# Weighting and adding the second half of y: one VectorE operation per column, in place of GpSimd's weighted copies

## The edit

GpSimd's weighted copies of half 1 are gone, with their semaphore, and so is the split of the `banded` calls around them. VectorE's one add per group of four columns becomes four `scalar_tensor_tensor` operations, each `(half 1 column * weight) + half 0 column`, with the weight as a per-partition scalar.

```diff
@@ GpSimd
             pool.memset(c1_sb[:, 3 * CH:], 0.0).then_inc(c1_padded, 1)
-            for n in range(BANDS_EARLY):
-                banded(n // 3, n % 3)
-
-            for g in range(NG):
-                pool.wait_ge(ld[f"y{g * YL // NG}"], 16 * TOP)
-                at = slice(g * GW, (g + 1) * GW)
-                pool.tensor_tensor(y_sb[:, 1, at, :], y_sb[:, 1, at, :], tw[:, 1, at].unsqueeze(2).to_broadcast([P, GW, C]),
-                                   ALU.mult).then_inc(y1_scaled, 1)
-            for n in range(BANDS_EARLY, FCH * 3 - 1):
+            for n in range(FCH * 3 - 1):
                 banded(n // 3, n % 3)
             root(1)
             banded(FCH - 1, 2)
@@ VectorE
             for g in range(NG + 2):
                 if g < NG:
                     dve.wait_ge(y0_scaled, g + 1)
-                    dve.wait_ge(y1_scaled, g + 1)
-                    at = slice(g * GW, (g + 1) * GW)
-                    dve.tensor_tensor(y_sb[:, 0, at, :], y_sb[:, 0, at, :], y_sb[:, 1, at, :], ALU.add).then_inc(y_ready, 1)
+                    dve.wait_ge(ld[f"y{g * YL // NG}"], 16 * TOP)
+                    for w in range(g * GW, (g + 1) * GW):
+                        last = dve.scalar_tensor_tensor(y_sb[:, 0, w, :], y_sb[:, 1, w, :], tw[:, 1, w:w + 1], y_sb[:, 0, w, :],
+                                                        ALU.mult, ALU.add)
+                    last.then_inc(y_ready, 1)
```

More of the change, by code:

```diff
@@ L368, in program @@
             sem("hid_ready"), sem("gelu_ready"), sem("hid_turned"), sem("hid_copied"), sem("res_ready"), sem("res_copied"))
-        y0_scaled, y1_scaled, y_ready, yt_ready, x1_ready = sem("y0_scaled"), sem("y1_scaled"), sem("y_ready"), sem("yt_ready"), sem("x1_ready")
+        y0_scaled, y_ready, yt_ready, x1_ready = sem("y0_scaled"), sem("y_ready"), sem("yt_ready"), sem("x1_ready")
         small_ready, small_copied, k3_parts, kron_ready = sem("small_ready"), sem("small_copied"), sem("k3_parts"), sem("kron_ready")
@@ L416, in program @@
         SPLIT_FIRST, SPLIT_LATE = 3, E - 2
-        BANDS_EARLY = 2
         LIN_EARLY = 4
```

## The program it belongs to

```python
tw = vals / vals.sum(axis=-1, keepdims=True)           # K = 2 weights per token
gathered = jnp.take_along_axis(eo, ..., axis=1)
return (wk * gathered).sum(axis=1)
...
x = x + _L0_conv_ref(_gn(x), ...)
x = x + _L1_conv_ref(_gn(x), ...)
```

## The kernel as it stood

| | |
|---|---|
| median of 3 runs | 566.68 us (566.62 to 568.41) |
| profiled execution | 566.5 us, span 564.7 us |
| TensorE matmul busy | 479.8 us (85%) |
| VectorE busy | 402.0 us (71%), 676 instructions |
| ScalarE busy | 196.7 us (35%) |
| GpSimd busy | 218.9 us (39%), 251 instructions |
| chain that ended last | PE 68%, DVE 20%, DMA 5% |

### One profiled run, no edit

The page is one execution under the profiler, slowest core; times in us unless marked ns, Lnnn a source line. Parts: engine busy times, 40 slices in busy tenths (PEclk is TensorE's granted clock), DMA queues, the critical chain, the costliest instruction groups (busy, mean ns, idle before and its releaser), DMA issues.

```text
span 564.7 us, 10180 instructions
## 1 busy us (share of the span) xinstructions
PE 479.8 (85%) x2778; PEld 423.8 (75%) x2779; DVE 402.0 (71%) x676; ACT 196.7 (35%) x476; POOL 218.9 (39%) x251
## 2 busy tenths in 40 slices
PE   0378675339999999999999999999999996988786
PEld 0366664239999999999999999999999993565543
DVE  4699899947777777777777777777777742954864
ACT  0045774413333333333233333333333312334244
POOL 0305635313344444333444444333433227983000
PEclk9997988859999999999999999999999999789999
DMA  8506900277767666566665656665666437200003
GB/s 231 168 0 134 197 10 2 70 202 197 216 202 206 197 198 200 197 201 203 191 203 194 201 190 201 201 196 185 211 200 198 140 95 237 97 2 0 2 0 111
DMA packets 58257, 85.89 MB, mean 152 GB/s; under 512 B 8389, under 2 KB 49477, under 8 KB 58007
## 3 DMA queue, kind: packets, MB, share of 16 engines
q1 hardware_dynamic: 49540, 50.29, 29.7%
q0 software_dynamic: 7952, 35.23, 21.0%
q10 hardware_dynamic: 738, 0.05, 0.1%
HBM read 42.84 MB, written 10.13 MB: 94 GB/s over the span
## 4 chain that ended last, share of the span: by engine, by line
PE 68%; DVE 20%; DMA 5%; issue 2%; ACT 2%; POOL 2%; SPq 0%; ACTq 0%; DVEq 0%; POOLq 0%
PE ps L846 62%; PE ps L973 4%; DVE arena L1334 3%; DMA lnb_sb<-in_ln_b 3%; DVE hood L1255 2%; DVE arena L1236 2%; DVE tile_e L1351 1%; DMA hood<-hood 1%; DVE stats L1207 1%; PE ps L908 1%; DVE arena L1341 1%; DVE tvar L1268 1%; PE ps L1174 1%; DMA hood<-hoods,src_idx 1%; DVE hood L1469 1%
## 5 line engine op out<-in xcount | busy, mean ns | idle before, releaser
L846 PE MATMUL ps<-wt_parts,hood_parts 128*128 x852 | 186.3, 354 | 17.4 <-DVE hood_parts L1437 17.4
L846 PEld LDWEIGHTS ps<-wt_parts,hood_parts 128*128 128x128 f32 x852 | 144.6, 191 | 18.4 <-issue 17.9
L573 POOL DMA_INDIRECT mixed<-loop_sb,dst_idx x71 | 70.1, 987 | 177.7 <-DVE loop_sb L1427 173.7
L1421 DVE STREAM_TRANSPOSE ps<-hood 128x896 f32<-128x896 f32 x71 | 130.3, 1836 | 11.1 <-DMA hood<-hood 6.7
L729 ACT ACTIVATE loop_sb<-ps 128x384 f32<-128x384 f32 x71 | 34.9, 491 | 225.5 <-PE ps L846 225.5
L1431 DVE COPY loop_sb<-ps 128x384 f32<-128x384 f32 x71 | 39.6, 557 | 69.2 <-PE ps L973 62.7
L846 PEld LDWEIGHTS ps<-w_sb,loop_sb 128*128 128x128 f32 x426 | 58.5, 191 | 19.6 <-issue 1.0
L846 PE MATMUL ps<-wt_high,hood_parts 128*128 x284 | 73.0, 338 | 0.0
L568 POOL DMA_INDIRECT hood<-hoods,src_idx x48 | 47.7, 995 | 32.4 <-DMA hood<-hood 13.3
L846 PE MATMUL ps<-w_sb,loop_sb 128*128 x426 | 57.2, 270 | 0.7 <-DVE loop_sb L1431 0.7
L846 PE MATMUL ps<-wt_whole,loop_sb 128*128 x142 | 57.2, 484 | 0.0
(11 more groups left out here) (245 smaller groups left out, 643.5 us busy)
## 6 DMA issues: line engine op xcount, KB each, us to landing
hood<-hood SPq DMA_DIRECT2D x192, 112.0 KB
hood<-loop_sb SPq DMA_DIRECT2D x92, 112.0 KB
hoods<-turn SPq DMA_DIRECT2D x4, 1164.0 KB, 17.1
tail<-mixed SPq DMA_DIRECT2D x8, 384.0 KB, 5.9
arena<-in_x SPq DMA_DIRECT2D x4, 384.0 KB, 6.8
w_sb<-in_w SPq DMA_DIRECT2D x1, 1152.0 KB, 14.3
hood<-in_x SPq DMA_DIRECT2D x1, 1152.0 KB, 7.1
out<-hood SPq DMA_DIRECT2D x6, 192.0 KB, 2.1
```

The costliest lines, as they stand in the source:

```text
L573: pool.indirect_dma_start(mixed[:, :], bass.IndirectOffsetOnAxis(ap=dst_idx[:, t:t + 1], axis=0), res[:, t % RING, :], None).then_inc(scat ...
L846: return pe.matmul(o, lhsT, rhs, start=first, stop=last, **more)
L1421: dve.transpose(turned.rearrange("p (k i t) -> p t k i", k=KC, t=QUART), quarters_sb[s % TURN].rearrange("p (t j k) -> p t k j", t=QUART, ...
```

## Expected

GpSimd's weighted copies were taken as the slowest lane between expert loop and second group norm, on the path ending last. On 566.5 us, 3.5 us later columns less 0.3 us returned gave 569.7 us, range 566.0 to 572.8.

## Measured

The kernel now needs 1.1% more time.

The changed kernel took 573.07 us (median of 9 runs, 572.21 to 576.01) against 568.64 us for the kernel before (566.62 to 570.35). The ratio is 1.0106, 95% interval 1.0082 to 1.0129: slower. The direction was forecast, as 3.0 us above a median of 566.68 us; the size was not, and the time lies 0.3 us above the range.

What follows compares the result with a forecast made beforehand.

Steps and rivals of the forecast that it cites:

- the prediction's mechanism: Between expert loop and second group norm: VectorE's 32 short instructions lose turns to GpSimd's bands more often than eight long ones.
- the two engines alternate by whole instructions: VectorE and GpSimd, both reading SBUF alone, take turns; a 256-element GpSimd operation holds the way about 0.5 us.
- The cost of a column: VectorE's column of 96 elements: about 0.18 us running free, about 0.4 us beside GpSimd's bands.
- The end of the column stretch: Last add before the second group norm at about 493, 3.5 us later than before; bands done near 490 to 491.
- GpSimd would return 0.3 us at its power operation: After the column stretch, GpSimd is free sooner for its power operation, which returns about 0.3 us.
- The rival forecast: Short VectorE instructions slip into gaps between GpSimd's; the column stretch ends near 487.8, for 565.0 us; chance of faster 0.12.

## Review

### Why the prediction was wrong in size, and right in direction

**The main cause.** The change made the kernel slower because VectorE's 32 short operations, each with two operands in SBUF, take turns with GpSimd's filter bands (multiplies and adds of 256 elements), which moved into the same stretch. The 32 operations take 13.0 us of VectorE's time in the changed kernel and 7.9 us when GpSimd is made to wait until they are through; the stretch from ScalarE's first scaling to the group statistics takes 18.9 and 18.5 us in two traces of the changed kernel, 13.8 us with GpSimd waiting, and 13.2 us in two traces of the kernel before. This was the prediction's mechanism, and the run with GpSimd waiting confirms it: the ratio to the kernel before fell from 1.0128 to 1.0065.

**That the two engines alternate by whole instructions when both read SBUF alone: right.** The row behind it, a 512-element operation of VectorE that takes 1.53 us beside GpSimd and 0.69 us alone, is repeated in small: four columns take 1.78 us beside GpSimd and 0.92 us without, two columns for each GpSimd operation, at the upper end of the one or two that were assumed. Operations of VectorE with one operand in PSUM lasted 0.67 us in both cases. The Trainium skill, SBUF — State Buffer, section "SBUF: two separate sides", has this as an exclusive lock between VectorE and GpSimd, held for a whole instruction, which a VectorE operation takes when both its inputs are in SBUF and the GpSimd operation reads SBUF; the traces agree, with 1.78 against 0.92 us for four operations of this kind and an unchanged 0.67 us for one with an operand in PSUM.

**The cost of a column: too low, and the first step that failed.** The prediction took 0.18 us for a column that runs free, on the line through operations of 384 and 512 elements, and 0.4 us beside GpSimd. Free, a column takes 0.23 us (0.92 us for four). Beside GpSimd it was 0.44 us over the first twelve (5.33 us) and again 0.44 us in the next two groups (1.78 us for four). Eight groups of 4 x 0.23 + 0.60 come to 12.2 us, which is what the run with GpSimd waiting shows (12.4 us), where the prediction had 10.6 us. The fixed part of a short operation can't be read off the slope between two long ones. The Trainium skill, VectorE: DVE Perf Modes, section "The TRN2 errata — SBUF-src ops pay a fixed extra latency per instruction", gives 58 cycles and one per element for SBUF to SBUF, an estimate of 0.16 us for 96 elements at VectorE's 0.96 GHz there. Here four columns took 0.92 us, and the measured 0.23 us decides.

**The end of the column stretch: forecast 3.5 us later, measured about 5.5 us.** The last add was put at 493, some 17 us behind ScalarE's first scaling; the statistics right behind it started 18.9 and 18.5 us behind it. With the columns mis-sized beside GpSimd and without, this step misses 2 us, the largest part of the error.

**That GpSimd would return 0.3 us at its power operation: the size came out, by another way.** VectorE's wait for that operation was 1.25 us before and 1.23 us after, mostly the operation's own length, 1.05 us; GpSimd was not late for it. But the operation started 1.80 and 1.94 us behind the copy of the group mean in two traces of the kernel before, and 1.46 us in two of the changed kernel. Before, filter bands still ran there, and one of VectorE's operations of 0.16 us took 0.48 and 0.64 us beside them; after, they were done.

**What the prediction left out, and put at nothing: TensorE's clock.** With slow groups of columns TensorE transposes 1.09 us of every 1.5 to 2.4 us, at a granted clock of 0.50 (1.2 GHz) from 481 to 501 us; before, it was back at 1.0 (2.4 GHz) by 488. The filler matmuls ahead of the group norm, whose results nobody uses, took 7.25 us in place of 5.43 us, and VectorE waited 2.1 us for the group mean, which TensorE computes behind them, in place of 0.4 us. With TensorE kept busy by more fillers the clock stayed at 1.0, the wait was 0.4 us again, and the ratio fell from 1.0128 to 1.0095. About 0.8 us of it comes back: right behind, a second set of fillers took 4.52 and 4.35 us in the two traces before, where the clock fell once more, and 2.83 us at the high clock after.

**The sum.** Over the three stretches the traces have +5.5 us (columns), +1.65 us (group mean) and -1.2 us (behind it: 0.4 by VectorE's operation that no longer waits for a band, the other 0.8 by the second fillers), 5.9 us in all as the difference of the means of two traces each, 45.85 and 39.95 us; the measured ratios stand for 6.0 us and, on another chip, 7.2 us. The forecast had +3.5 and -0.3 us on 566.5 us. It was 2.0 us short on the columns and 1.65 us short on the group mean, and it missed the 0.8 us that the second fillers give back. The time missed by 3.4 us; the 0.7 us that these terms leave is less than the 3.7 us by which nine executions of the kernel before differ. With both causes taken away, GpSimd waiting and TensorE kept warm by fewer fillers, the kernel took 567.77 us against 566.58 us, ratio 1.0023 (0.9996 to 1.0049), with the column operations still in it. So the two causes carry most of the slowdown. A rest of up to 2.8 us that they would not explain can't be excluded.

**The rival forecast, that short VectorE operations slip into GpSimd's gaps for 565.0 us: wrong.** The first columns took 0.44 us each beside GpSimd and 0.23 us without it: two of them fit into each turn, and then VectorE waits for a GpSimd operation. One column operation lasts 0.30 us when it needn't wait, and up to 0.80 us when it must.

### What to carry to other kernels

Before one engine's work is handed to VectorE, look at what the freed GpSimd will do in that time: if both read SBUF with VectorE on two operands there, count turns, and move the GpSimd work behind the stretch. An operand in PSUM may serve as well, as the 0.67 us of the residual adds in both cases suggest; that was not tried on the column operations. Take the price of a short instruction from a short instruction's row, not from the slope between long ones. And when a stage gets slower, look at how densely TensorE still works in it: its clock can stay low and charge the next stage, where nothing was changed.

### What the runs showed of the hardware that was not expected

- A `scalar_tensor_tensor` of 96 elements with a per-partition scalar starts its successor after 0.23 us, where 512 elements with a constant take 0.60 us: some 0.13 us are fixed, not 0.08 (with 1.0 ns per element, as 0.60 us for 512 and 0.47 us for 384 give). Whether the scalar operand or the shortness is behind it was not tried.
- With GpSimd waiting, TensorE's granted clock was 0.50 from 479.75 to 486.9 us, while it transposed 1.09 us of every 1.52 us, and on into the fillers behind, until 493.7 us. With GpSimd waiting and one filler more in each group it was 1.00 throughout, with 0.64 us of transposes and 0.81 us of filler in the same 1.52 us.
- The clock's drop near 530 us came in one of two traces of the same unchanged kernel, and cost 2.6 us there (7.21 against 4.64 us for 26 matmuls). It is one source of the 3.7 us by which nine executions of that kernel differ (566.62 to 570.35 us).
